# Two fused layers on eight cores: expert blocks of 576 rows, and three reorderings

### What is the reference?

```python
xn = _layernorm(x, axis=-1)
s = _L0_attn_ref(xn, Wq, bq, Wk, bk, Wv, bv)
g = _silu(_L0_ffn_ref(xn, w_gate, w_up, w_down))     # FP4 quantize and dequantize inside
x = x + s * g
xn = _layernorm(x, axis=-1)
s = _L1_attn_ref(xn, norm_w, A_w, A_b, B_w, C_w, D_w, out_w, out_b)
g = _silu(_L1_ffn_ref(xn, norm_weight, gate_w, w1, b1, w2, b2))
x = x + s * g
...
# _L1_ffn_ref, top 2 of 8 experts for each token
    gate_scores, expert_idx = jax.lax.top_k(gate_logits, TOP_K)
    ...
        h = jax.nn.gelu(tokens @ W1.T + B1, approximate=False)
        o = h @ W2.T + B2
        return (acc + c[:, None] * o, None)
```

### What does the change do?

CAP becomes 576. Each matmul of w1 then has 288 columns instead of 320. The w2 stage does four blocks of 128 rows and a last one of 64 rows, for which both column halves of the output are computed side by side: one on the first 64 columns of the array, one on the last 64, into the two halves of one PSUM bank. The transposed load of expert 0's rows is issued before the last of the first four scan channels instead of after it. In `mix`, the product of s and g goes to GpSimd for all but the last two tiles. The statistics of row tiles 4 to 7 are issued ahead of the first weight unit, the others one query tile earlier, and the loads of x ahead of the transposes; the second load of q/k weights moves behind the statistics. `chunk(0, 1)` is issued ahead of the `rows` of the last tile.

```diff
+            if i + 4 < NT:
+                load_x(i + 4)
             after(Y, k_xn[i])
             k_xT[i] = done_by(Y.dma_start_transpose(
...
-            if i + 4 < NT:
-                load_x(i + 4)
...
         for i in range(4):
             stats(i)
+        after(V, k_con)
+        k_init = done_by(V.tensor_scalar(bqs[:], bqs[:], 0.125, None, ALU.mult), p.ved)
+        load_wqk(1)
+        for i in range(4, 8):
+            stats(i)
         for u in range(3):
             load_row(u)
...
-            if hp == 0 and qt < 3 and kc == 0:
+            if hp == 0 and qt < 2 and kc == 0:
                 for i in range(4):
-                    stats(4 * (qt + 1) + i)
+                    stats(4 * (qt + 2) + i)
...
         def mix(t):
-            after(V, k_g[t, 0], k_g[t, 1], k_sl[t], k_xm[t])
-            V.tensor_tensor(gg[:], gg[:], st[:], ALU.mult)
-            V.drain()
+            if t < NT - 2:
+                after(G, k_g[t, 0], k_g[t, 1], k_sl[t])
+                after(V, k_xm[t], done_by(
+                    G.tensor_tensor(gg[:], gg[:], st[:], ALU.mult), p.pod))
+            else:
+                after(V, k_g[t, 0], k_g[t, 1], k_sl[t], k_xm[t])
+                V.tensor_tensor(gg[:], gg[:], st[:], ALU.mult)
+                V.drain()
             k_mx[t] = done_by(V.tensor_tensor(gg[:], gg[:], xm[:], ALU.add), p.ved)
...
         mix(NT - 1)
+        next(nxt)
         rows(NT - 1)
...
-CAP = 640
+CAP = 576
...
+        chunk(0, 1)
+        scale_w(1, 0)
+        yield
+
         k_zT[3] = l0["z", NT - 1]
...
-        for ch in range(1, 4):
+        for ch in range(2, 4):
             chunk(0, ch)
             scale_w(1, ch - 1)
...
         for nk in range(2, K0):
             load_w(nk + 1)
+            if nk == K0 - 1:
+                load_xT(0)
             for ch in range(4):
                 chunk(nk, ch)
...
-            for blk in range(NBLK):
+            for blk in range(NBLK + 1):
                 o_ = ost[ost_n[0] % 2]
                 k_o_free = k_o.get(ost_n[0] - 2)
+                s0 = e * CAP + blk * 128
+                if blk == NBLK:
+                    b = 4 + (blk % 2) * 2
+                    after(T, k_mm2.get(b))
+                    for hc in range(16):
+                        for half in range(2):
+                            inst = T.matmul(
+                                pq[b][64 * half:64 * half + 64, :],
+                                hTe[:, hc * CAP + blk * 128: (hc + 1) * CAP],
+                                ring[4 + hc // 4][:, (hc % 4) * D + half * 512:
+                                                  (hc % 4) * D + (half + 1) * 512],
+                                start=(hc == 0), stop=(hc == 15),
+                                tile_position=(0, 64 * half))
+                    k_mm = done_by(inst, p.ted)
+                    after(V, k_mm, k_b2[e], k_o_free)
+                    for half in range(2):
+                        q_ = slice(64 * half, 64 * half + 64)
+                        k_mm2[b] = done_by(V.tensor_tensor(
+                            o_[q_, 0:512], pq[b][q_, :],
+                            b2b[e % 2][q_, half * 512:(half + 1) * 512], ALU.add), p.ved)
+                    after(Y, k_mm2[b])
+                    for half in range(2):
+                        k_o[ost_n[0]] = done_by(Y.dma_start(
+                            out=os_h.ap()[s0:s0 + 64, half * 512:(half + 1) * 512],
+                            in_=o_[64 * half:64 * half + 64, 0:512]), p.oss[ost_n[0] % 2], 16)
+                    ost_n[0] += 1
+                    continue
...
-        load_w(K0 + 1, k_oall[0])
-        after(Y, k_oall[1])
+        after(Y, *k_oall)
+        load_w(K0 + 1)
```

More of the change, by code:

```diff
@@ L271, in narrative @@
             k_cast = done_by(G.dma_start(out=t[:], in_=dram[h].ap()), p.cst1, 16)
-        load_wqk(1)
         G.memset(kon[:, 0:1], 1e-5)
@@ L280, in narrative @@
             V.memset(strided_ap(vs[i], 64, [[65, NT * 4], [1, 1]]), 1.0)
-        after(V, k_con)
-        k_init = done_by(V.tensor_scalar(bqs[:], bqs[:], 0.125, None, ALU.mult), p.ved)
         def stats(i):
@@ L1891, in narrative, with load_xT @@
             scale_w(2, ch)
+        k_xT, k_mm1 = {}, {}
+        def load_xT(e):
+            if e < NE:
+                after(Y, k_mm1.get(e - 2), k_sc if e == 0 else None,
+                      k_first if e == 1 else None)
+                k_xT[e] = done_by(Y.dma_start_transpose(
+                    out=xTe[e % 2][:].rearrange("p (j c) -> p j c", j=ND),
+                    in_=xs_h.ap()[e * CAP:(e + 1) * CAP, :]), p.xrs[e % 2], 16)
         for nk in range(2, K0):
             load_w(nk + 1)
+            if nk == K0 - 1:
+                load_xT(0)
             for ch in range(4):
@@ L1898, in narrative @@
         k_wfree = k_wm[K0, 3]
[L1900 to L1908, removed]
         k_b2, b2_free = {}, {}
@@ L1919, in narrative @@
         load_b2(0)
-        load_xT(0)
         after(G, k_sc, k_xT[0])
@@ L1976, in narrative @@
                         b2b[e % 2][:, half * 512:(half + 1) * 512], ALU.add), p.ved)
-                s0 = e * CAP + blk * 128
                 after(Y, k_mm2[b])
```

### What does the profiler show before the change?

One profiled execution on the slowest core, in us unless ns is written; L12 is line 12 of the kernel. 1 busy time (PEld: TensorE's weight loads), 2 busy tenths in 40 slices (PEclk: granted clock), 3 DMA queues, 4 the chain that ended last, 5 costly groups with the idle time before them and its releaser, 6 DMA issues.

```text
span 2153.5 us, 32095 instructions; the slowest of 8 cores (2115.7 to 2153.5 us)
## 1 busy us (share of the span) xinstructions
PE 1847.1 (86%) x9920; PEld 898.2 (42%) x9920; DVE 1165.9 (54%) x1597; ACT 738.0 (34%) x986; POOL 258.9 (12%) x428
## 2 busy tenths in 40 slices
PE   2489999898878888888886887799999999999888
PEld 1234444443334434334333333545655555554432
DVE  2667777777768888888887443010001001105878
ACT  1456777677751212121221311201211121122353
POOL 1110000000000212122120251100100010001220
PEclk9699999999899999999998898899999999999999
DMA  7654454654694445443335892979999999947876
GB/s 176 166 112 125 138 123 111 136 127 108 127 211 106 148 121 157 124 137 106 92 102 145 206 275 75 143 151 178 170 184 182 170 177 183 183 97 255 274 218 214
DMA packets 340726, 335.67 MB, mean 156 GB/s; under 512 B 217168, under 2 KB 266576, under 8 KB 340560
## 3 DMA queue, kind: packets, MB, share of 16 engines
q1 hardware_dynamic: 274656, 222.27, 40.4%
q0 software_dynamic: 60624, 100.78, 26.1%
q10 hardware_dynamic: 5280, 10.49, 1.4%
HBM read 278.79 MB, written 78.38 MB: 166 GB/s over the span
## 4 chain that ended last, share of the span: by engine, by line
PE 46%; DVE 16%; DMA 12%; SPq 11%; issue 6%; ACT 4%; DVEq 2%; POOL 1%; another core or an unknown queue 0%; ACTq 0%; POOLq 0%
SPq L1906 9%; PE psum L1731 9%; PE psum L1964 8%; PE psum L530 6%; DMA e_ring<-w2T 5%; PE psum L419 5%; PE psum L729 5%; PE psum L504 4%; DMA os<-e_ost 3%; PE psum L746 3%; DVE a_qb L351 3%; DVE s_bm L330 3%; DVE a_hh L339 2%; DVE a_hh L737 2%; PE psum L2095 2%
## 5 line engine op out<-in xcount | busy, mean ns | idle before, releaser
L729 PE MATMUL psum<-a_wgu,a_xqT 128*128 128x512 bf16 (+1 forms) x1536 | 328.8, 371 | 76.7 <-DVE a_hh L737 70.5
L1974 DVE TENSOR_TENSOR e_ost<-psum,e_b2b 128x512 f32<-128x512 f32 x80 | 54.2, 690 | 542.3 <-PE psum L1964 442.4
L517 ACT ACTIVATE a_ex<-psum 128x1024 bf16<-128x1024 f32 (+1 forms) x320 | 282.1, 896 | 133.5 <-PE psum L510 69.0
L1964 PE MATMUL psum<-e_ring,e_hTe 128*128 128x512 bf16 x1280 | 282.4, 383 | 22.5 <-DMA e_ring<-w2T 16.8
L1939 PE MATMUL psum<-e_xTe,e_ring 128*128 128x320 bf16 x2048 | 281.2, 300 | 13.4 <-DMA e_xTe<-xs 13.1
L1731 PE MATMUL psum<-s_zT,e_wb 128*128 128x512 bf16 x1024 | 238.4, 396 | 51.2 <-DVE e_wb L1691 27.6
L729 PEld LDWEIGHTS psum<-a_wgu,a_xqT 128*128 128x128 bf16 x1536 | 150.7, 100 | 249.8 <-issue 109.9
L1949 ACT ACTIVATE e_hTe<-psum,s_b1s 128x640 bf16<-128x640 f32 x128 | 101.7, 794 | 442.9 <-PE psum L1939 442.9
L1939 PEld LDWEIGHTS psum<-e_xTe,e_ring 128*128 128x128 bf16 x2048 | 200.8, 98 | 93.9 <-issue 14.2
L419 PE MATMUL psum<-a_xnT,a_wqk 128*128 128x512 bf16 x512 | 149.2, 393 | 65.5 <-DMA a_xnT<-a_xnb 65.5
L1964 PEld LDWEIGHTS psum<-e_ring,e_hTe 128*128 128x128 bf16 x1280 | 125.4, 99 | 178.3 <-issue 32.5
(11 more groups left out here) (139 smaller groups left out, 1747.0 us busy)
## 6 DMA issues: line engine op xcount, KB each, us to landing
e_ring<-w1T POOLq DMA_DIRECT2D x32, 1024.0 KB, 34.0
e_ring<-w2T POOLq DMA_DIRECT2D x32, 1024.0 KB, 24.8
a_row<-wgu SPq DMA_DIRECT2D x44, 512.0 KB, 4.0
os<-e_ost SPq DMA_DIRECT2D x40, 512.0 KB, 5.3
e_wf<-wabcd_t SPq DMA_DIRECT2D x32, 512.0 KB
a_row<-wd_flat SPq DMA_DIRECT2D x22, 512.0 KB, 4.6
xs<-e_zero ACTq DMA_DIRECT2D x10, 1024.0 KB, 4.6
a_xt<-x SPq DMA_DIRECT2D x16, 512.0 KB, 5.6
```

The source lines that it names most:

```text
L517: k_ex[n] = done_by(A.activation(pair(ex[n % 3], c, 512, 2, w), pair(pq[2 * (n % 2)], c, 512, 2, w), AF.Exp), p.sed)
L729: inst = T.matmul(pq[b + gu][:, 0:hw], xqT[t % 2][:, j * 128:(j + 1) * 128], wgu[:, o + j * hw:o + (j + 1) * hw], start=(j == 0), stop=(j ...
L1964: inst = T.matmul(pq[b][:], hTe[:, hc * CAP + blk * 128: hc * CAP + (blk + 1) * 128], ring[4 + hc // 4][:, (hc % 4) * D + half * 512: (hc ...
```

### How long did it take before?

| what | us |
|---|---|
| time before, median of 3 runs (lowest to highest) | 2164.07 (2161.3 to 2164.7) |
| the profiled execution: its time / span of the slowest core | 2155.06 / 2153.5 |
| spans of the 8 cores | 2115.7 to 2153.5 |
| PE busy, DVE busy, ACT busy, POOL busy | 1847.1, 1165.9, 738.0, 258.9 |

### What happened to the run time?

The edit saved 4.1% of the run time.

The changed kernel takes 0.9593 of the time before (95% interval 0.9565 to 0.9622): 2073.4 and 2077.3 us against 2161.3 to 2164.7, about 88 us less. (Executions in which the cores of one or both dies ran several per cent slower, at a lower granted clock, are left out of every comparison here.) The profiled execution took 2077.32 us, the spans of its cores are 2030.4 to 2075.4 us, against 2115.7 to 2153.5. The profiled execution of the kernel before, 2155.06 us, was a little shorter than the timed ones, so the stages read from the profiles account for some 78 of the 88 us.

A forecast was written before the change was run, and what follows sets the result against it. It took TensorE (563.6 of 585 us busy) and w2 refills to bound the experts; savings of 36, 27, 8, 10, 12 and 4 us sum to 97, so 2067 us, between 2028 and 2108.

The forecast's parts named there:

- first expert: Expert stage: loses the 13.1 us wait for rows, most of 16.8 us of w2 waits, and columns: about 27 us.
- six middle experts: Expert stage: 34 + 31 + 1.5 = 66.5 us each instead of 72.5, 36 us less in all.
- last expert, no refill behind it: End of the expert stage: no w2 refill follows, so 8 us less.
- FFN of layer 0, product off VectorE: Layer 0's FFN: product on the chain costs 1.23 us a tile, 17 us for 14 tiles, of which 10 counted.
- start, statistics earlier: Kernel start: TensorE waits for transposed rows whose statistics stood behind weight units until 70 us and later; 12 us less.
- earlier scan chunk: Scan chunk issued earlier: 4 us less.
- 34 us of refill: Expert stage: w2 refill takes 33.84 us, starts only when the w2 stage ends, will not hide behind 31 us.
- TensorE's need for an expert: Expert stage: TensorE alone would need about 62.5 us for an expert instead of 70.5.
- the two queues: Expert stage: weights keep the DMA engines at 76.8% and all else at 30.6%, over 100% together.
- The column tiles: w2 stage: five blocks become four and a half if two column tiles run at the same time, 28 us less.

### Why was the prediction right, and which term of it was off?

The forecast was 2067 us, 97 less than before, in a range of 2028 to 2108. Measured was 0.9593 of the time before, about 2076 us, 88 less. The direction, the range and the mechanisms of the large terms held; the sizes did not all, and that the sum came so close is partly luck: terms that were too large by some 25 us met terms that were too small by 12.

**What made the kernel faster.** Four things, in us of the mean core. Blocks of 576 instead of 640 rows are the largest: with blocks of 640 put back alone, the expert stage is 32.9 us longer (576.9 against 544.0). The load of expert 0's rows ahead of the last early scan channel: the first expert takes 71.5 us with the old block size and all else changed, and 90.8 before, 19.3 less: 12.4 of waiting for rows, 3.2 of the gap in front of w2, whose pieces come sooner, and the rest in a w1 and a w2 stage that now run at full clock (before, at a granted clock of 0.92 to 0.96 in this w1 stage on every core). This load was not put back by itself. The statistics ahead of the weight units: 13.6 (619.2 against 605.6 us to the first gate/up matmul with them put back alone). The product on GpSimd: 12.9 (568.1 against 555.2 us for the FFN of layer 0 with it put back alone). Together 78.7. That the mean span fell by as much is chance: another 7 us came at the start and in the FFN, and other stages lost about as much.

**Term by term.**

| term of the forecast | forecast | measured |
|---|---|---|
| first expert: no wait for rows, earlier w2 pieces, fewer columns | -27 | -25.9 (90.8 to 64.9) |
| six middle experts | -36 (72.5 to 66.5 each) | -17.3 (72.05 to 69.17 each) |
| last expert, no refill behind it | -8 | -6.7 (71.0 to 64.3) |
| FFN of layer 0, product off VectorE | -10 | -13.8 |
| start, statistics earlier | -12 | -19.9 |
| earlier scan chunk | -4 | not seen; its stage without the wait for rows +4.4 (136.8 to 141.2) |
| late scan channels and the end | none | +0.4 |

**The term that was mis-sized: the middle experts.** The forecast said that TensorE's work for an expert falls by a tenth but the refill of w2 cannot shrink, can start only when the w2 stage ends, and would outlast the w1 stage; it priced that as 34 us of refill, 1.5 us that it did not explain and 31 us of w2, 66.5 us an expert. The mechanism was right: the refill, from the end of w2 to the landing of its last piece, took 36.0 us in the mean of the middle experts before and 35.9 after; with refills of half the bytes it took 21.7, the middle experts 64.37 us, what an expert takes with no wait, and the whole stage 27.6 us less.

Three sizes were off, 3.1 us for each expert together. The w2 stage is the largest, 32.96 us against 31: behind no wait it takes 31.31, and the other 1.65 us go with a lower clock after the wait, which the forecast had put at nothing. On core 0, TensorE idled 4 us for a refill, and in the next 4 us its granted clock was 0.57 of 2.4 GHz, mostly the level of 1.2, so that 11 matmuls started instead of 20; 39 of the 48 middle w2 stages began like this, at 0.50 to 0.66. The time from the end of w2 to the next w2 is the second, 36.2 us against 35.5: the 33.84 us that were read as a refill are only a DMA piece of the chain, and in that very instance the last piece landed 37.5 us after the end of w2, 3.6 of them GpSimd's issue of the four loads, pieces of their own in the chain. The third is the start of the sum, 72.05 us before and not 72.5. So half of the 6 us promised for each middle expert is gone, 19 us for the six.

TensorE's need for an expert, 62.5 us in the forecast, is a slip that its sum does not use: 563.6 us less 28 and 28 leaves 63.5 for each of the 8, and 64.2 were measured on core 1.

**Why the refill is that long.** It shares the DMA engines. Without the transposed row loads of experts 2 to 7, and with all weights loaded, the middle experts took 65.30 us instead of 69.17. The refill, to the landing of its last piece, fell from 35.9 to 32.3 us. The forecast had read the two queues, 76.8% and 30.6% and so over 100% together, as full, and that was the sign: in front of them part of the shorter TensorE stage turned into a wait, on core 1 from 16.8 to 29.0 us for w2 pieces. The w1 pieces and the stores move beside the refill too; what they cost it was not tried.

**The column tiles.** The forecast counted on the two halves of the 64-row block running at the same time, with no row to show it. They do: the block's 32 matmuls take 3.59 us on the chain, and the eight blocks 29.2 us, against 56.8 with the halves one after another on the same 64 columns. The Trainium skill, "TensorEngine Tiling (Array Packing)", section "Key Properties", states that different tiles can run matmuls in parallel; the trace agrees, with a factor of 1.95. With the halves one after another the expert stage took 21.2 us more, of 27.6 us of matmul time, mainly since the gaps in front of w2 then fall from 31.6 to 27.2 us.

**The terms that were too small.** For the FFN the forecast took 10 of 17 us, 1.23 us for each of 14 tiles; 12.9 came through. VectorE sets the pace of the tile there, as TensorE's wait for it on core 1 shows: 70.5 us before, 53.5 changed, 68.2 with the product back. The other 4 may have gone where the product on GpSimd held VectorE up (4.0 to 10.8 us on a core, see the last section), which no run shows. For the start it took 12; the statistics alone gave 13.6, and the order of the loads probably the other 6.3, which was not tried by itself. TensorE's wait for transposed rows fell by more, from 65.5 to 35.5 us on core 1, but 18.1 us of waiting for the attention's `a_qT` from ScalarE came up there in its place.

**What stays open.** The scan chunk issued ahead of the last `rows` was put at 4 us. The stage that holds it fell from 149.2 to 141.2 us, but before, 12.4 of it was the wait for expert 0's rows; without that wait it grew by 4.4, so nothing of the chunk is seen. In this stage the cores of the changed kernel lie between 127.9 and 164.0 us, and the means of six further runs that all keep the chunk lie between 136.4 and 143.2; a few us cannot be read from it, and the chunk was not tried alone. Nor was the last part of the diff, which moves a load of scan weights behind the wait for the last stores of the experts; the stage behind it grew by 1.6 us. The same spread is why single times of the slowest core say less than stage means: before and after, the slowest core had one of the longest such stages (164.6 and 164.0 us).

### What carries over to other kernels?

Where TensorE work is cut in front of a buffer that is refilled only after its last reader, take the refill from the end of that reader to the landing of the last piece, with the issue of all its DMAs, and compare that with what is left to hide it; a DMA piece of a chain is only a part. Where the shares of the DMA queues come to 100% or more together, as here, expect part of the saved matmul time to turn into waits (here half of what the middle experts were to save). Price what comes behind such a wait as well: here the granted clock was down to 0.50 to 0.66 at the start of 39 of 48 w2 stages, which cost 2.0 us each beside the wait. The traffic to look at is then what runs beside the refill, here the transposed row load. To tell what each part of a bundled change gave, stage lengths averaged over the cores were sharper than total times: put-back runs whose total ratios overlapped differed clearly in the stage that they touched.

### What did the runs show of the hardware that was not expected?

VectorE can be held up by the product on GpSimd. On core 0 of the changed kernel, VectorE's and then GpSimd's timeline (start us, us, engine, line, operation):

```profile
1028.79 1.22 DVE L335 SCALAR_TENSOR_TENSOR a_hh<-a_hh,s_rc 128x1024 f32<-128x1024 f32 x1
...
1031.45 3.29 DVE L347 SCALAR_TENSOR_TENSOR a_qb<-a_qb,s_bm 128x1024 bf16<-128x1024 bf16 x1
1034.89 0.69 DVE L738 TENSOR_TENSOR a_hh<-a_hh,psum 128x512 f32<-128x512 f32 x1 [0.16 <-issue]
```

```profile
1031.31 2.34 POOL L775 TENSOR_TENSOR a_gg<-a_gg,a_st 128x1024 f32<-128x1024 f32 x1 [4.65 <-ACT a_gg L752]
```

The `scalar_tensor_tensor` of line 347 takes 1.22 us as a rule. Here it began 0.14 us after the GpSimd product and took 3.29 us, ending 1.09 us after the product did, as if it had stood still and then run almost in full. This instruction was held up like this, up to 3.41 us, on cores 0, 3 and 4 only. But VectorE's `tensor_scalar` instructions were held up on every core, as on core 1, where 0.20 us is the rule for line 330 and the product ends at 1104.33:

```profile
1102.41 1.98 DVE L330 TENSOR_SCALAR s_bm<-s_bm 128x64 f32<-128x64 f32 x1
```

```profile
1101.98 2.35 POOL L775 TENSOR_TENSOR a_gg<-a_gg,a_st 128x1024 f32<-128x1024 f32 x1 [6.68 <-ACT a_gg L752]
```

It goes the other way, too: products that began while a `scalar_tensor_tensor` of VectorE ran took 2.9 to 3.2 us instead of 2.35. Added up over the lines 330, 342 and 347 against their medians, VectorE lost 4.0 to 10.8 us on a core in the FFN. In the kernel before, and with the product put back on VectorE, no instruction of these lines ran longer on any core, so the product on GpSimd is the cause. The Trainium skill, "SBUF — State Buffer", section "Who interferes with whom", states that a VectorE instruction with two inputs in SBUF contends with a GpSimd instruction that reads SBUF, that the contention is an exclusive lock, and that the order of issue decides which of the two blocks; the row of line 347 agrees. The product still gained 12.9 us of the FFN in the mean. In the six kernels that have it on GpSimd, the FFN took 557.6 us in the mean of the 24 cores on which line 347 was held up at least once, and 554.5 on the 24 others; that the lost time lengthens the FFN fits this, but no run shows it by itself.
